# Three super-blocks of four blocks in place of four of three, in a CIN recommendation tower on eight cores

**Profiler page.** One profiled execution on the slowest core, in us unless ns is written; L12 is line 12 of the kernel. 1 busy time (PEld: TensorE's weight loads), 2 busy tenths in 40 slices (PEclk: granted clock), 3 DMA queues, 4 the chain that ended last, 5 costly groups with the idle time before them and its releaser, 6 DMA issues.

```text
span 201.1 us, 2947 instructions; the slowest of 8 cores (195.5 to 201.1 us)
## 1 busy us (share of the span) xinstructions
PE 178.3 (89%) x774; PEld 133.5 (66%) x774; DVE 148.9 (74%) x388; ACT 114.7 (57%) x382; POOL 137.8 (68%) x142
## 2 busy tenths in 40 slices
PE   0097379999849999999997999999999999999995
PEld 0042367866637776767684768777777778877994
DVE  3214239699499899999989999799989698985000
ACT  2112038773635587648687557686766878884013
POOL 4777708887798889898989888572855658664000
PEclk9999757999999999999999999999999999999999
DMA  4684951623712650024994015961000000000000
GB/s 71 167 167 125 270 138 18 189 27 59 208 46 20 152 163 12 2 22 107 259 297 165 3 18 159 235 167 21 0 0 0 8 5 7 0 2 0 3 0 0
DMA packets 22376, 16.64 MB, mean 83 GB/s; under 512 B 12950, under 2 KB 20951, under 8 KB 22231
## 3 DMA queue, kind: packets, MB, share of 16 engines
q1 hardware_dynamic: 20983, 16.12, 31.5%
q0 software_dynamic: 1376, 0.33, 2.8%
HBM read 15.63 MB, written 0.49 MB: 80 GB/s over the span
## 4 chain that ended last, share of the span: by engine, by line
PE 54%; DMA 18%; DVE 16%; SPq 5%; issue 4%; POOL 3%; ACT 1%; DVEq 0%
PE t_bank L687 34%; PE x_bank L666 8%; DVE prod L211 6%; DMA x_columns<-emb 6%; DMA emb<-table,idx 6%; DVE acc L563 6%; DMA prod<-x_columns 5%; PE g_bank L767 4%; PE g_bank L704 3%; POOL prod L211 2%; DVE x L575 2%; PE t_bank L752 2%; SPq L255 1%; SPq L230 1%; SPq L249 1%
## 5 line engine op out<-in xcount | busy, mean ns | idle before, releaser
L455 ACT ACTIVATE scaled<-t_bank,x_scale 128x128 f32<-128x128 f32 x320 | 90.3, 373 | 38.6 <-PE t_bank L687 36.3
L687 PE MATMUL t_bank<-w_hi,x_hi 128*128 128x512 f32 (+1 forms) x160 | 75.7, 473 | 2.2 <-ACT x_hi L441 1.3
L563 DVE SCALAR_TENSOR_TENSOR acc<-t_bank,x_scale,acc 128x128 f32<-128x128 f32 x256 | 72.0, 338 | 6.1 <-PE t_bank L687 5.5
L687 PE MATMUL t_bank<-w_lo,x_hi 128*128 128x512 f32 (+1 forms) x160 | 63.0, 394 | 0.0
L687 PE MATMUL t_bank<-w_hi,x_lo 128*128 128x512 f32 (+1 forms) x160 | 62.9, 393 | 0.0
L359 POOL DMA_INDIRECT emb<-table,idx x43 | 44.0, 1024 | 12.0 <-issue 10.8
L390 POOL TENSOR_TENSOR fold<-fold,scaled 128x512 f32<-128x512 f32 x30 | 40.1, 1335 | 5.7 <-ACT scaled L455 1.7
L211 DVE TENSOR_TENSOR prod<-x_left,prod 120x384 f32<-120x384 f32 (+2 forms) x42 | 35.4, 868 | 6.8 <-DMA prod<-x_columns 4.5
L687 PEld LDWEIGHTS t_bank<-w_hi,x_hi 128*128 128x128 f32 x160 | 30.6, 191 | 12.5 <-DVE acc L563 1.7
L687 PEld LDWEIGHTS t_bank<-w_lo,x_hi 128*128 128x128 f32 x160 | 30.8, 192 | 8.9
L666 PE MATMUL x_bank<-prod,w_sum 120*128 120x384 f32 (+2 forms) x98 | 33.0, 443 | 4.0 <-DVE prod L211 3.6
(11 more groups left out here) (53 smaller groups left out, 104.6 us busy)
## 6 DMA issues: line engine op xcount, KB each, us to landing
prod<-x_columns SPq DMA_DIRECT2D x12, 240.0 KB
w<-w_t SPq DMA_DIRECT2D x1, 2496.0 KB
prod<-x_columns SPq DMA_DIRECT2D x12, 180.0 KB
g_all<-w_t SPq DMA_DIRECT2D x3, 512.0 KB
prod<-x_columns SPq DMA_DIRECT2D x6, 140.0 KB
prod<-x_columns SPq DMA_DIRECT2D x3, 280.0 KB
top<-w_top SPq DMA_DIRECT2D x1, 768.0 KB, 9.1
x_left<-x_columns SPq DMA_DIRECT2D x4, 180.0 KB
```

The lines of the kernel that those rows point to most:

```text
L455: last = nc.scalar.activation(scaled[n % 2][a][:, i * H:(i + 1) * H], t_bank[(CHUNKS * n + c) % T_BANKS][:, i * H:(i + 1) * H], ACT.Copy, ...
L563: nc.vector.scalar_tensor_tensor(total, t_bank[(CHUNKS * n + c) % T_BANKS][:, x * H:(x + 1) * H], x_scale[:, n, j:j + 1], total if e >= CH ...
L687: last = nc.tensor.matmul(bank[:, 0:w], x[s % 2][:, cols], wt[:, fields], start=(i == 0), stop=(i == 2))
```

**Starting point.**

| What | Before |
|---|---|
| Time, median of 3 runs | 203.7 us (202.98 to 203.77) |
| Span of the profiled execution, slowest core | 201.1 us (the eight cores: 195.5 to 201.1) |
| TensorE (PE) busy | 178.3 us, 89% of the span |
| VectorE (DVE) busy | 148.9 us, 74% |
| GpSimd (POOL) busy | 137.8 us, 68% |
| ScalarE (ACT) busy | 114.7 us, 57% |
| Products of 384 columns and smaller on VectorE | 42 instructions, 35.4 us |
| Multiplies of the first layer on TensorE | 98 instructions, 33.0 us |
| Gathers issued by GpSimd | 43 instructions, 44.0 us |
| Chain that ended last, share of the span | PE 54%, DMA 18%, DVE 16%, SyncE queue 5%, POOL 3% |

**Reference program.**

```python
e = jnp.stack([tbl_f[ids[:, f]] for f in range(39)], axis=1)      # 39 tables of 16 columns: (1024, 39, 16)
# three CIN layers; X0 = e, and Xi starts as e:
#   Xi = einsum('hjk,bjd,bkd->bhd', W.reshape(H, 39, Fi), X0, Xi) + b;  res.append(Xi.sum(axis=2))   (H = 128)
h = concatenate([z, dense_ctx], axis=1)                            # z: (1024, 384), dense_ctx: (1024, 16)
h = maximum(h @ W_top1 + b_top1, 0)                                # 400 -> 512
h = maximum(h @ W_top2 + b_top2, 0)                                # 512 -> 256
y = h @ W_top3                                                     # 256 -> 1
```

**Patch.** The last twelve blocks form three super-blocks of four blocks (512 columns) where they formed four of three (384 columns). A gather then serves 4 fields of 32 rows (128 partitions) where it served 5 fields of 24 rows (120 partitions), so a super-block takes ten gathers in place of eight. The lists that place products, multiplies and late gathers are rewritten: the late gathers are 20, ten for each of the last two super-blocks, and stand behind the folds of blocks 0 to 6 as 4, 3, 3, 3, 3, 2, 2.

```diff
-SUPER_BLOCKS = [1, 1, 2, 3, 3, 3, 3]
+SUPER_BLOCKS = [1, 1, 2, 4, 4, 4]
...
-FIRST_TILES = [TILES, TILES, TILES, 3, 3, 3, 3]
+FIRST_TILES = [TILES, TILES, TILES, 3, 3, 3]
...
-POOL_PRODUCTS_AFTER = (3, 5)
+POOL_PRODUCTS_AFTER = (3, 7)
...
 EARLY_SUPERS = 4
-LATE_GATHERS = [8, 4, 2, 2, 3, 3, 2]
+LATE_GATHERS = [4, 3, 3, 3, 3, 2, 2]
...
-SPLIT_TILES = {1: [[0, 1, 2, 3, 4, 5, 6]], 2: [[0, 1, 2, 3, 4], [5, 6]], 3: [[0, 1, 2], [3, 4], [5, 6]]}
-
-MULTIPLY_AFTER = {1: [[5, 5, 6, 6, 7, 7, 7]], 2: [[4, 5, 6, 8], [2, 3, 5]], 3: [[5, 7], [2, 4, 6], [4, 6]]}
+SPLIT_TILES = {1: [[0, 1, 2, 3, 4, 5, 6]], 2: [[0, 1, 2, 3, 4], [5, 6]], 4: [[0, 1], [2, 3], [4, 5], [6]]}
+
+MULTIPLY_AFTER = {1: [[5, 5, 6, 6, 7, 7, 7]], 2: [[4, 5, 6, 8], [2, 3, 5]], 4: [[5, 7], [5, 7], [5, 7], [4]]}
```

**Forecast.** TensorE and VectorE, nearly full from 59 to 159 us, would hardly win back stalls from late supply: 203.7 + 9 (block 8) + 10 (block 4) + 2 (start) - 1 = about 223 us; predicted 222.5 us, range 213 to 230.

**Effect.** Run time went up by 18.4%.

| | Before | Changed |
|---|---|---|
| Median time | 203.74 us (202.98 to 204.22, 4 runs) | 241.2 us (240.37 to 242.04, 4 runs) |
| Ratio, 95% interval | | 1.1835 (1.1797 to 1.1873) |
| Span of the profiled execution | 201.1 us | 239.6 us |
| Spans of the eight cores | 195.5 to 201.1 us | 228.8 to 239.6 us |
| Mean granted clock of the slowest core | 0.975 | 0.879 |

The prediction was 222.5 us with a range of 213 to 230: the direction was right and the size about half of what it had to be.

A forecast was written before the change was run, and what follows sets the result against it.

The forecast's parts named there:

- 9 us for block 8: VectorE's block 8: sixth super-block's data 10 to 12 us late, GpSimd running ahead by 1 to 4, leaving 9 us.
- 10 for block 4: Block 4: fifth super-block's data at 89 us against a first product at 76.30; with block 2's shift, about 10 us stall.
- 2 for the start: Start: the fourth super-block's load, already waited for by VectorE at 55.40 us, is a third larger: 2 us more.
- 1 saved: TensorE and VectorE: seven instructions fewer of each kind save perhaps 1 us of overhead; the arithmetic stays.
- neither engine would win a stall back: From 59 to 159 us TensorE and VectorE are nearly full, so a stall of either is hardly won back.
- GpSimd ran ahead as said: Block 8's supply: GpSimd, with fewer gathers, runs ahead by some 1 to 4 us, reducing the lateness to 9.
- 13 to 15: Block 8's chain: last gather issued at 113.65 us behind the fold of block 6, data at 127 to 129 us.
- 8 to 10 us: Late load from issue to product: 8 to 10 us, taken from a 384-column load with its product at 55.40 us.
- 89 against 76.30: Block 4: gathers, landing, store and load add 4, 2, 3 and 9 us, data at 89; first product at 76.30.
- block 2's shift: Block 2's own shift, counted against block 4's late data, leaving about 10 us of stall; no separate size given.
- the 3 us allowed for it: GpSimd, four gathers instead of eight after block 0: fold of block 2 ends about 3 us earlier against the blocks.
- can hold TensorE a little longer: Block 4: diagonal loads of blocks 2 and 3 queue behind the late load and can hold TensorE; no size given.

**Why the direction was right and the size was wrong.**

**The main cause.** A block is 8 batch rows; the embeddings of a super-block (two to four blocks here) are gathered by GpSimd, stored and loaded back by SyncE, and multiplied by VectorE while the blocks of the super-block before it run. The changed kernel is 37.5 us slower because the embeddings of the fifth and sixth super-block are gathered too late. Their last gathers stand in GpSimd's program behind the folds of blocks 2 and 6, while VectorE multiplies them from the start of blocks 4 and 8. It then sat idle for 12.3 and 12.4 us for their loads. With nothing changed but the places of the gathers, the kernel took 212.5 us. With the diagonal loads of blocks 2 and 3 also issued ahead of the late store, it took 205.89 us in place of 241.2. The reverse holds as well: the kernel before, its super-blocks of three blocks untouched, took 239.2 us with its gathers moved as late. That kernel had three stalls of 9.3 to 10.7 us on VectorE where the changed one had two of 12.3 and 12.4 us. So the width of the super-blocks is not the main cause, but it made each stall longer.

**What failed.** The prediction's terms were 9 us for block 8, 10 for block 4, 2 for the start and 1 saved, which add up to 223.7 us; it gave that as about 223 and then as 222.5. On the profiled cores the same terms came out as 14.5, 18.8, 9.4 and 4.2 saved. Two steps failed. The load of a 512-column super-block was counted at the length of one of 384 columns, and the diagonal loads queued behind it, with the halved clock after each stall, were counted at nothing.

**Right: which chain.** The prediction laid the chain gather, store, load, product against its new, earlier need in blocks 4 and 8. Both stalls came in those blocks. It also said that neither engine would win a stall back. Where the kernels can be compared, blocks 5 to 7 and from block 9 on, the changed one gained only 1.7 and 2.5 us.

**Mis-sized: block 8, 9 us predicted, 14.5 us found.** The start of the chain was right. GpSimd ran ahead as said: the last gather was issued 5.2 us ahead of block 8's first addition, against 2.4 us for the same gather before. But the chain behind that gather took 18.5 us, where the prediction had put 13 to 15. The load alone took 11.5 us from its issue to the first product. The prediction had used "8 to 10 us", measured on 384 columns, and had not made it longer for a third more bytes. In block 2 the same scaling shows without any gather in the way: 9.8 us before (45.64 to 55.40) for 384 columns, 13.5 us after (48.03 to 61.50) for 512. With the gathers of the kernel before moved late, its loads of 384 columns took 7.9 to 11.4 us on the eight cores, against 11.0 to 15.2 us for the late loads of the changed kernel.

**Mis-sized: block 4, about 10 us predicted, 18.8 us found against the kernel before.** Against the 8.4 us that block 4 takes when its supply is in time, the loss is even 21.6 us. The wait of VectorE was 12.3 us. That is near the 12.7 us that the prediction had (89 against 76.30) before it took off block 2's shift, but by luck. The chain from the last gather to the product took 20.0 us, not about 15, and the last gather came 6.8 us ahead of block 4, not about 2. GpSimd had run further ahead than the 3 us allowed for it: its fold of block 2 ended 9.4 us ahead of block 4, against 1.7 before. Most of the rest came from the step that the prediction had brushed off with "can hold TensorE a little longer". The diagonal loads of blocks 2 and 3 stood in SyncE's queue behind the late load, and TensorE, which needed them, went on 5.3 us after VectorE's first product. It was idle from 85.6 to 103.5 us. With those loads alone moved ahead, the kernel took 234.89 us, 6.3 us less.

**Missing: the clock.** No term stood for it, though every stall ended in it. In the later part of the hole of 17.9 us and behind it, from 90 to 108 us, the granted clock read 0.50, the lower of TensorE's two levels (1.2 GHz), and it read 1.00 again from 110 us on. At 0.50 the 512-column matmuls start 0.43 us apart (105.09 and 105.52) and at 1.00 0.233 us. The Trainium skill, "TensorE: Matmul & The Clock Gate", section "Part 1: The HAM clock gate", says that the array runs at half rate by default and that activity releases it. The trace agrees with its 0.50 in the hole and its 1.00 once TensorE had been at work again. Over the whole kernel TensorE's busy time went from 178.3 to 185.2 us with 14 instructions fewer, and to 177.2 us with gathers and diagonal loads early. So about 8 us of busy time stand for the restarts at half clock. The kernel's time paid less for them. Block 8 took 14.8 us more than with its supply in time (22.7 against 7.9 us), of which VectorE's wait was 12.4 us; that leaves an estimated 2.4 us at most for the clock. No run has the stalls without the clock.

**Mis-sized the other way: the savings, 1 us predicted.** With gathers and diagonal loads early, the time from block 4's first addition to the end is 119.5 to 119.9 us on the eight cores. Before it is 122.6 to 126.2 us on the eight cores, 125.6 on the slowest. So this part became some 3 to 6 us shorter. The prediction counted only the fixed cost of seven instructions of each kind. In this part VectorE's product time shrank from 21.4 to 11.5 us and TensorE's busy time from 121.9 to 117.4 us; which of them set the pace was not tried. The groups of the products over the whole kernel, by shape, first before and then with gathers and diagonal loads early (busy us, mean ns):

```profile
L211 DVE TENSOR_TENSOR prod<-x_left,prod 120x384 f32<-120x384 f32 x28 | 29.1, 1051 | 2.2 <-issue 2.2
```

```profile
L211 DVE TENSOR_TENSOR prod<-x_left,prod 120x512 f32<-120x512 f32 x21 | 17.2, 823 | 5.4 <-DMA prod<-x_columns 5.4
```

With GpSimd idle a product of 384 columns took 0.55 us and one of 512 columns 0.69, so nearly half of the 1051 ns is stretch. How much of the gain is due to the width and how much to the moved schedule was not tried.

**Mis-sized: the start, 2 us predicted, 9.4 us found.** On the profiled cores block 4's first addition came at 84.9 us where it had come at 75.5; over the eight cores it came at 76.0 to 84.9 and at 72.5 to 75.5 us. Blocks 2 and 3 cost 4.4 + 1.7 us of it, again with a longer load for 512 columns and a halved clock behind the wait. The other 3.4 us were lost ahead of block 2, and why stays open. Together with the gain of the later blocks this leaves the 1.2% (0.6% to 1.9%) that the kernel with gathers and diagonal loads early lies above the kernel before. With that super-block at 384 columns, block 4 started 79.1 us after the start instead of 84.3, which is why the remainder is put there. But seven of the eight cores then waited in block 4 for the next super-block, for up to 7.7 us, so its supply would have to come earlier too. The kernel as a whole took 209.97 us then, as it also ran into a new wait of 6.2 us in block 7. So this last share is read from traces and not shown by a time.

**What to carry to other kernels.**

When a stage is made wider, its supply is needed earlier against the work that covers it and takes longer to arrive: list each producer's last issue, its whole chain at the new size, and the first use, and move the issues until the chain fits. Everything that stands behind a late wait in a queue served in order is late with it, so follow the loads behind it to their readers too. A stall of an engine whose clock falls when idle costs more than its length: add the restart, read from a stretch of the trace at the lower level (here an estimated 2 us of the kernel's time behind a stall of 12 us).

**What the runs showed of the hardware.**

- **A load's time grows with its size even when it is the one waited for.** From the issue of a super-block's load to the first product, 512 columns took 13.5, 12.3 and 11.5 us on the profiled core of the changed kernel, and 384 columns 9.8 us before. With the gathers of the kernel before moved late, 384 columns took 9.8, 11.4 and 9.6 us in blocks 4, 7 and 10.
- **VectorE's products stretch beside GpSimd's additions.** Two products of 384 columns took 3.27 us from 76.30 us on in the kernel before, while GpSimd added 512-column tiles from 76.26 us on. With the gathers moved late two of them took 1.03 us from 130.38 us on, while GpSimd stood idle. In that run, where GpSimd is idle more, the same 28 products had a mean of 663 ns against 1051. The Trainium skill, "SBUF — State Buffer", section "Who interferes with whom", says that a VectorE `tensor_tensor` with both inputs in SBUF contends with GpSimd's reads, and that issue order decides which of the two blocks. The numbers fit the contention; no run here varies the order alone.
- **The full clock made the 512-column matmuls 1.8 times as fast as the half clock, not twice.** They start 0.43 us apart at a granted clock of 0.50 and 0.233 us apart at 1.00. The Trainium skill, "TensorE: Matmul & The Clock Gate", section "Wait — 56ns, not 53.3ns?", gives 426.7 ns from start to start at 512 columns cold (1.2 GHz) and 215.7 ns warm (2.4 GHz). The first agrees with 0.43 us here; the second does not, and the measured 233 ns stands for this kernel.
